# Attention with q read at a step of 4 columns, and the windows of v on every second partition

## The diff under test

The parts of q are read at a step of 4 columns and not 8: `q_bd` gets an index for the unit within the half, outside the blocks, and only the unit's 4 chunks stay innermost. A DMA of `queries` now fills one head of one unit with both parts, in runs of 256 bytes; there are 8 per half as before, of 64 KB each. The scratch tensor `q_parts` is laid out by group and part within a channel's row, and line 824 reorders a block by four units of four chunks (before: two halves of eight).

In `prob` the high and the low part are interleaved: columns 16, 18, ... hold the high part of the window's 44 keys, columns 17, 19, ... the low part. In `vals` the rows of v follow: partitions 16, 18, ..., 110 get 48 rows (44 and 4 more, which meet zero probabilities) with both parts, in runs of 2 KB, and partitions 17, 19, ..., 111 the high part of the same rows in runs of 1 KB. These are two DMAs per group, of 1536 KB and 768 KB. `v_parts` has both parts of a token side by side.

```diff
+VROWS = 48
+VFIRST = 16
+VTAIL = VROWS - CHUNK - NS
...
-            place = scratch["q"][part, :, bass.ds(u.n * KC * GROUP, KC * GROUP)]
+            place = scratch["q"][:, bass.ds(u.n, 1), part, :].rearrange("p t n -> p (t n)")
...
-            place = scratch["v"][part, bass.ds(u.n * GROUP + NS, GROUP), :]
+            place = scratch["v"][bass.ds(u.n * GROUP + NS, GROUP), part, :]
...
-            value = value.rearrange("p (a q c) -> p a q c", a=2, q=CHUNK)
-            total = total.rearrange("p (a c q) -> p a q c", a=2, q=CHUNK)
+            value = value.rearrange("p (a q c) -> p a q c", a=SUB, q=CHUNK)
+            total = total.rearrange("p (a c q) -> p a q c", a=SUB, q=CHUNK)
...
-        q_bd = sb("q_bd", [P, 2, 2, KC, P, QCHUNKS], F16)
+        q_bd = sb("q_bd", [P, 2, QUNITS, 2, KC, P, CHUNKS], F16)
...
+        def prob_hi(u):
+            return prob[:, u.u % 2, :, VFIRST:VFIRST + 2 * WIN:2]
+        def prob_lo(u):
+            return prob[:, u.u % 2, :, VFIRST + 1:VFIRST + 2 * WIN:2]
...
-                        columns = scratch["q"][:, rows, bass.ds(g.n * KC * GROUP, KC * GROUP)].rearrange(
-                            "a p (g n) -> p a g n", g=KC)[:, :, :, half * QCOLS:(half + 1) * QCOLS]
-                        for part in range(2):
-                            sp.dma_start(q_bd[rows, half, part, :, rows, :].rearrange("p g m c -> p g (m c)"),
-                                         columns[:, part]).then_inc(q_loaded[half], 16)
+                        columns = scratch["q"][rows, bass.ds(g.n, 1), :, :].rearrange(
+                            "p t a (g v n) -> v p (t a g) n", g=KC, n=P)
+                        for unit in range(QUNITS):
+                            sp.dma_start(
+                                q_bd[rows, half, unit, :, :, rows, :].rearrange("p a g m c -> p (a g) (m c)"),
+                                columns[half * QUNITS + unit]).then_inc(q_loaded[half], 16)
...
-                    for part, at in ((0, 0), (0, WIN), (1, 0)):
-                        rows = scratch["v"][part, bass.ds(g.n * GROUP, GROUP + 2 * NS), :]
-                        windows = bass.AP(rows.tensor, rows.offset, [[C, WIN], [CHUNK * C, GROUP // CHUNK], [1, C]])
-                        sp.dma_start(vals[at:at + WIN, g.u, :, part, :], windows).then_inc(v_loaded[g.u], 16)
+                    rows = scratch["v"][bass.ds(g.n * GROUP, GROUP - CHUNK + VROWS), :, :]
+                    for at, parts in ((VFIRST, 2), (VFIRST + 1, 1)):
+                        windows = bass.AP(rows.tensor, rows.offset,
+                                          [[2 * C, VROWS], [CHUNK * 2 * C, GROUP // CHUNK], [1, parts * C]])
+                        sp.dma_start(vals[at:at + 2 * VROWS - 1:2, g.u, :, 0:parts, :].rearrange("p w a c -> p w (a c)"),
+                                     windows).then_inc(v_loaded[g.u], 16)
...
-                        act.copy(prob[:, u.u % 2, :, 0:WIN], score[:, u.u % 4]).then_inc(s["p_hi"], 1)
+                        act.copy(prob_hi(u), score[:, u.u % 4]).then_inc(s["p_hi"], 1)
...
-                        pool.tensor_tensor(out=prob[:, u.u % 2, :, WIN:2 * WIN], in0=score[:, u.u % 4],
-                                           in1=prob[:, u.u % 2, :, 0:WIN], op=ALU.subtract).then_inc(s["p_lo"], 1)
+                        pool.tensor_tensor(out=prob_lo(u), in0=score[:, u.u % 4],
+                                           in1=prob_hi(u), op=ALU.subtract).then_inc(s["p_lo"], 1)
...
-                                    q = q_bd[:, half, a, kc, :, place % QUNITS * CHUNKS + c]
+                                    q = q_bd[:, half, place % QUNITS, a, kc, :, c]
...
-        "q": nc.dram_tensor("q_parts", [2, P, KC * TOKENS], F16).ap(),
+        "q": nc.dram_tensor("q_parts", [P, GROUPS, 2, KC * GROUP], F16).ap(),
...
-        "v": nc.dram_tensor("v_parts", [2, TOKENS + 2 * NS, C], F16).ap(),
+        "v": nc.dram_tensor("v_parts", [NS + TOKENS + VTAIL, 2, C], F16).ap(),
```

More of the change, by code:

```diff
@@ L207, in _ @@
                                          zeros[:, 0:KC * NS].rearrange("p (g c) -> p g c", g=KC)).then_inc(padded, 16)
-                            sp.dma_start(scratch["v"][part, at:at + NS, :], zeros[0:NS, :]).then_inc(padded, 16)
+                        for at, rows in ((0, NS), (NS + TOKENS, VTAIL)):
+                            sp.dma_start(scratch["v"][at:at + rows, part, :], zeros[0:rows, :]).then_inc(padded, 16)
                     sp.wait_ge(wb_masked, 1)
@@ L1003, in attention_phase @@
     QUNITS = UG // 2
-    QCHUNKS = QUNITS * CHUNKS
-    QCOLS = QUNITS * P
     HALF = ROWS // PAIRS
@@ L1259, in scores @@
                     if place % QUNITS == 0:
-                        pe.wait_ge(q_loaded[half], 16 * HG * 2 * (g.n + 1))
+                        pe.wait_ge(q_loaded[half], 16 * HG * QUNITS * (g.n + 1))
                     for pair in range(PAIRS):
@@ L1286, in weigh @@
                     if place == 0:
-                        pe.wait_ge(v_loaded[g.u], 16 * 3 * (g.h + 1))
+                        pe.wait_ge(v_loaded[g.u], 16 * 2 * (g.h + 1))
                     need(pe, s["out_first"], u.n + 1)
```

## The computation

```
x = x + 0.5 * ffn(layernorm(x))
x = x + attn(layernorm(x))
x = x + 0.5 * ffn(layernorm(x))

# attn: each token i attends to the K = 13 tokens around it, NS = K // 2 = 6
q, k, v = split(x @ qkv_w.T + qkv_b)
ni  = clip(i - NS, 0, L - K)
nbr = ni[:, None] + arange(K)
attn = softmax(einsum('bhld,bhlkd->bhlk', q, k[nbr]) + rpb[:, bidx])
out  = einsum('bhlk,bhlkd->bhld', attn, v[nbr]) @ proj_w.T + proj_b
```

## Where the time went without the edit

| | |
|---|---|
| median of 3 runs | 3375.26 us (3371.84 to 3376.33) |
| the profiled execution, its own time | 3373.88 us |
| its span, first to last instruction | 3372.0 us |
| around the span | 1.9 us |
| mean granted TensorE clock | 0.962 of full speed |
| second phase, first score matmul to last weighing | 1750 to about 2853 us |

### One profiled run, no edit

One profiled execution on the slowest core, in us unless ns is written; L12 is line 12 of the kernel. 1 busy time (PEld: TensorE's weight loads), 2 busy tenths in 40 slices (PEclk: granted clock), 3 DMA queues, 4 the chain that ended last, 5 costly groups with the idle time before them and its releaser, 6 DMA issues. The chain is left out here.

```text
span 3372.0 us, 68516 instructions
## 1 busy us (share of the span) xinstructions
PE 3001.5 (89%) x24864; PEld 1829.5 (54%) x24864; DVE 2306.3 (68%) x3170; ACT 1888.3 (56%) x2323; POOL 1911.1 (57%) x1497
## 2 busy tenths in 40 slices
PE   0399999999999999999978999999999999499999
PEld 0244444444444444444447877777777776244444
DVE  7467666666666766666556666666666665799995
ACT  2355555555555555556545666665666666566662
POOL 3354554554455455445326666666666665788883
PEclk9699999999999999999978999999999999699999
DMA  2123233323323323332247767677767674344442
GB/s 76 63 88 113 88 113 113 107 93 115 119 92 113 113 94 106 113 113 95 93 127 187 191 189 191 189 185 194 188 181 194 187 192 117 115 151 149 149 148 86
DMA packets 339610, 449.44 MB, mean 133 GB/s; under 512 B 23048, under 2 KB 254496, under 8 KB 331168
## 3 DMA queue, kind: packets, MB, share of 16 engines
q1 hardware_dynamic: 339360, 445.57, 43.4%
HBM read 243.85 MB, written 201.38 MB: 132 GB/s over the span
## 5 line engine op out<-in xcount | busy, mean ns | idle before, releaser
L761 DVE TENSOR_TENSOR fq_out_lo<-fq_val,fq_out_hi 128x512 f16<-128x512 f32 x384 | 460.7, 1237 | 289.8 <-ACT fq_out_hi L829 289.8
L946 PE MATMUL fq_acc<-fq_y_hi_t,w_qkv 128*128 128x512 f16 x2048 | 614.6, 379 | 1.6 <-ACT fq_y_hi_t L842 1.6
L1186 ACT ACTIVATE att_ctx<-att_o_ps 32x512 f32<-32x512 f32 x512 | 300.9, 588 | 365.0 <-PE att_o_ps L1295 358.7
L829 ACT CAST fq_out_hi<-fq_val 128x512 f16<-128x512 f32 x384 | 237.3, 618 | 319.1 <-DVE fq_val L758 311.0
L1270 PE MATMUL att_s_ps<-att_k,att_q_bd 128*128 128x44 f16 x6144 | 388.4, 217 | 26.2 <-DMA att_q_bd<-q_parts 16.9
L1270 PEld LDWEIGHTS att_s_ps<-att_k,att_q_bd 128*128 128x128 f16 x6144 | 382.1, 170 | 27.0 <-issue 26.0
L946 PE MATMUL fq_acc<-fq_y_lo_t,w_qkv 128*128 128x512 f16 x1024 | 388.5, 379 | 0.0
L946 PEld LDWEIGHTS fq_acc<-fq_y_hi_t,w_qkv 128*128 128x128 f16 x2048 | 200.1, 98 | 243.6 <-ACT fq_y_hi_t L842 1.8
L946 PE MATMUL fq_acc<-w_qkv,fq_y_hi_t 128*128 128x512 f16 x1024 | 304.9, 380 | 16.7 <-ACT fq_val L824 16.7
L966 PE MATMUL fq_acc<-w_ffn,fq_f_hi_t 128*128 128x512 f16 x1024 | 310.7, 386 | 1.4 <-DVE fq_f_lo_t L806 1.4
L632 PE MATMUL ffn_acc<-w_ffn,ffn_hi_t 128*128 128x512 f16 x1024 | 306.8, 381 | 4.5 <-DVE ffn_x_ring L518 4.4
(11 more groups left out here) (188 smaller groups left out, 6510.2 us busy)
## 6 DMA issues: line engine op xcount, KB each, us to landing
att_v<-v_parts SPq DMA_DIRECT2D x96, 704.0 KB
att_k<-k_parts SPq DMA_DIRECT2D x64, 524.0 KB, 7.1
fq_x<-in_L_attn_x SPq DMA_DIRECT2D x32, 1024.0 KB, 6.8
x_after_ffn<-fq_x SPq DMA_DIRECT2D x32, 1024.0 KB, 4.3
att_q_bd<-q_parts SPq DMA_DIRECT2D x512, 64.0 KB, 3.8
att_x<-x_after_ffn SPq DMA_DIRECT2D x32, 1024.0 KB, 5.9
x_after_attention<-att_x SPq DMA_DIRECT2D x32, 1024.0 KB, 9.2
ffn_x_ring<-x_after_attention SPq DMA_DIRECT2D x32, 1024.0 KB, 6.3
```

What stands on the lines that cost most here:

```text
L761: dve.tensor_tensor(out=out[1][:, b], in0=val[:, b % RING], in1=out[0][:, b], op=ALU.subtract).then_inc(s["out_lo"], 1)
L829: act.copy(out[0][:, b], val[:, b % RING]).then_inc(s["out_hi"], 1)
L946: op = pe.matmul(acc[:, b % RING], w, m, start=(kc == 0 and (a, c) == (0, 0)), stop=(kc == KC - 1 and (a, c) == PARTS[-1]))
L1186: return act.activation(ctx_f[rows, u.u % 2].rearrange("p g (c q) -> p g c q", q=CHUNK), o_ps[rows, :, :, h, :], ACT.Copy, scale=1.0 / P_UP)
```

## On the chip

The edit saved 3.3% of the run time.

The changed kernel takes 3262.5 us (median of 4 runs, 3259.68 to 3269.69) against 3373.94 us for the kernel before in the same session (4 runs): a ratio of 0.9673, 95% interval 0.9655 to 0.969. The forecast was 3227 us with a range of 3135 to 3340.

What follows compares the result with a forecast made beforehand. The prediction took TensorE to bound the second phase, its score pace set by the weight loads. From the profiled 3373.9 us it took 147 us for these loads and 0 for all else: 3227 us, range 3135 to 3340.

Steps and rivals of the forecast that it cites:

- TensorE is the bound, and the fetch of the weights sets the score's pace: Second phase: TensorE alone sets the time; fetching weights at a step of 8 columns, not the columns moved, costs 60 ns.
- Pace of 36 ns, 1.15 us a unit, 147 us: Score loads, 48 a unit: 60 ns falls to 36, saving 1.15 us a unit and 147 us over 128 units.
- The line over the bytes walked over: Score load price by bytes walked in a partition, from 15 ns at 256 to 60 at 2,048: 34 ns at 1,024.
- rival D: Any step costs 60 ns in the score loads, so pace and time stay: 3374 us, chance 0.10.
- The 2.9 us of a turn: TensorE's issue wait once per turn of the second phase's loop, eight units: 2.9 us, kept unchanged.
- A: The forecast case: score pace of 25 to 45 ns, TensorE the bound, 3160 to 3282 us, chance 0.62.
- Transfers of q, 20 ns for an added run, hidden: q's DMAs, 4,096 runs for 2,048: 41 us of engine time more per group, under the 0.93 ceiling, nothing on the path.
- B: DMA becomes the bound once an added run costs over 40 ns; at 63 ns 3329 us, chance 0.10.
- E: Slower: short runs into SBUF cost 100 ns each, line 1270 waits for q on every half, 3492 us, chance 0.08.
- Transfers of v, 0: v's DMAs, 1,536 runs for 2,112: at most 36 us of engine time per group saved, hidden, so 0.
- Stepped probabilities: Probabilities at a step of 4 bytes: POOL's line 1228 at most 0.8 us longer, covered by its wait; ACT nothing.
- C: Score loads at full rate: pace of 19 ns, about 1.8 us a unit let through, 3144 us, chance 0.10.

Runs made afterwards that it cites:

- v alone: The kernel before with only the v and probability part of the change, q still at a step of 8: 3371.63 us, ratio 0.9989.
- the fastest version: The changed kernel with TensorE's instructions of the second phase written out straight, without a loop: 3179.22 us, ratio 0.9403.

## Afterwards

### Why the prediction was right, and where its sizes were off

*TensorE is the bound, and the fetch of the weights sets the score's pace*: right. With the step alone undone the gain is gone (3373.46 us), with the step alone varied the pace runs from 25 to 62 ns.

*Pace of 36 ns, 1.15 us a unit, 147 us*: mechanism right, size a little small. It is 33 ns, 1.29 us and 165 us. The line over the bytes walked over gave 34 ns, and the 2 ns added for the hand-over were not there. That line holds only up to step 8: rival D's doubt, two steps seen and a line between them, was a fair one, since the line would have failed beyond. The floor, at steps 1 and 2, is 25 ns and not the 19 of the columns.

*The 2.9 us of a turn*: this is the term that was missing. The prediction took them out of the unit and put them back unchanged, and asked of the added transfers only whether q would be late. They lengthen the turn instead: 3.32 to 7.81 us, 58 us in all. That is nearly the distance from 3374 - 165 = 3209 to the 3269.7 of the profiled execution. That 3262.5 us still lies in A's 3160 to 3282 is in part luck: the range was drawn for the pace, and a turn that grows was not in it; the larger gain of the unit, 165 instead of 147 us, made up for 18 of the 58 us. The cause is shown as far as this: no backward jump, no cost (turns of 0.0 and 0.38 us); more transfers at an unchanged unit, longer turns; fewer at a short unit, short turns. That the thing waited for is code is the reading that fits. In the packet records of before, at all 13 turns, a 16 KB packet of the instruction queue starts within 0.2 us of the end of TensorE's last weighing, takes 0.93 to 1.90 us, and ends 1.6 to 1.8 us before TensorE goes on. After the change, the last packet starts 0.5 to 1.5 us behind the weighing, takes 1.57 to 2.18 us, and ends 1.6 to 2.7 us before. By the pages this queue moves 223 such packets in either kernel, and 195 in both with TensorE's second phase straight.

*Transfers of q, 20 ns for an added run, hidden*: too dear and too simple. A run of 512 bytes took 36.5 ns on average, one of 256 bytes takes 24.5: 2,048 x 36.5 = 75 us a group became 4,096 x 24.5 = 100, which is 12 ns for an added run. Hidden as a transfer, yes; the cover it used was not free, as the turns show. The 0.93 taken as the ceiling of the DMA share was none: it went to 0.99 with TensorE at full work, and to 1.07. The Trainium skill's 512 bytes for line rate (page "DMA: Bandwidth & Descriptors", section "Specifications"), which the rivals B and E had beside them, show as less bandwidth per run (10.4 against 14.0 bytes a ns), but not as a price that would have borne out E.

*Transfers of v, 0*: right in the loop (3266.17 with, 3262.5 without the old v), wrong once TensorE doesn't pause: 68 us. The prediction counted runs at one price, and a run's price changes with where its partitions lie (78 to 133 ns for 1 KB); it also missed that 44 partitions leave 5 of 16 engines out. Which of these the 68 us come from is open.

*Stepped probabilities*: POOL from 1550 to 1689 ns, inside the bound. ACT was given nothing and pays 0.23 us (762 to 988 ns). DVE's line 1183, whose shape didn't change, went from a median of 682 to 1200 ns. The step is not what slows it: with v alone it stays at 682. The traces show it beside POOL's addition to `att_x` (line 1258): where none of that runs at the same time it takes 680 to 692 ns in both kernels, and beside it up to 1672. Before, 3 of 128 stood beside it; after, with shorter units, 112, at 1233 ns on average. All three lie under waits. DVE's may show there: its wait for the projection fell by 0.2 us a unit and not by 1.1, while ACT's for the weighing fell by 1.29 and POOL's two waits by 1.0 together. Line 828 stays at 772 ns, as said.

*What would show it*: score run 1.74 us, inside 1.7 to 1.9; no new wait for q; but 31.3 us a group (4 x 6.854 + 7.81 / 2) instead of 29.4, through the turn. Of the rivals B, D and E are out; C's full rate exists, at steps of 1 and 2, not at 4. SP's wait before q fell from 299.2 to 172.0 us over the same stretch: the lead that the fastest version uses up.

### What to carry to other kernels

A load of weights at a step is priced by the 16-byte pieces it touches: compare its pace with that of a contiguous load before looking at columns, and lay the operand out so that as many neighbours as possible are used at once. When a change adds DMA work "under cover", look for what else goes through the DMA engines: a loop's turn on the engine that sets the time is a cost of its own, it grows with the transfers in flight as it begins, and code written out straight there was worth 83 us more (3262.5 to 3179.2). Count a transfer's engines beside its runs, since a mean share of 0.89 can hide 11 engines at 1.04.

### What was not expected of the hardware

- The pace of scores has a floor of 25 ns at steps 1 and 2, rises by 6.7 ns per column up to 8 and then stops at 60 to 62 ns.
- Turns of the same loop cost 3.3 us on average in the kernel before and 7.8 after the change, by the transfers in flight as they begin; behind a pause of 5.32 us the granted clock was 0.72 over 10.5 us, behind one of 2.65 us it was 1.00, and behind one of 2.70 us the transposes took 1.03 us and not 0.61.
- A subtraction on DVE that takes 682 ns alone took up to 1672 ns beside an addition on POOL.
- More engines on the same transfer can be slower: 133 ns for a 1 KB run into 48 dense partitions, 78 ns into 44.
- A cast to float16 at a step of 4 bytes costs ACT 0.23 us for 704 elements a partition, POOL's subtraction 0.14 us.
